# Turning part of the input through DRAM and VectorE instead of TensorE in an attention and MLP kernel, and ScalarE's order at the end of attention

## The chip, the core and the metric

The kernel runs on one core of a Trainium2 chip. The metric is the device time of one execution in microseconds (us). The engines are called as in the profile: PE is TensorE, DVE is VectorE, ACT is ScalarE, POOL is GpSimd, SP is SyncE. Each has its own instruction stream, and they wait for each other by semaphores. SP and ACT issue DMAs on queues of their own.

## The reference

```python
def attention(x, qkv, o_proj, gamma, beta):            # x: 4 x 2048 x 512, f32
    x_norm = (x - mean) / sqrt(var + 1e-5) * gamma + beta
    q, k, v = x_norm @ qkv[:, :512], x_norm @ qkv[:, 512:1024], x_norm @ qkv[:, 1024:]
    scores = where(causal, q @ k.T / sqrt(512), -inf)
    return softmax(scores) @ v @ o_proj + x

def ffn(x, w1, w3, w2, wr):                            # x: 8192 x 512
    gates, indices = top_2(softmax(x @ wr.T)), normalised
    h = silu(silu(x @ w1.T) @ w3.T) @ w2.T
    out = zeros; for k in 0, 1: out[indices[:, k]] += gates[:, k] * h
    return out                                         # only rows 0 to 7 are ever added to

x = layernorm(x + attention(x, ...))
x = layernorm(x + ffn(x, ...))
```

## The kernel before

Every product of matrices is split: each f32 operand is kept as a high part of type fp32r and a low part that is the rest, and PE adds three products (high by high, high by low, low by high: lines 351 to 353). So each operand, when it comes to be used, costs one rounding on ACT or DVE and one subtraction on DVE.

Before the batches the kernel folds the weights: m = Wq Wk^T and wvo = Wv Wo. Then a score is x m x^T, with g = x m in the place of q, and the values are v = x wvo.

The four batches are done one after the other, each in 16 tiles of 128 queries. Four tiles are a group, so a batch has 4 groups. For a group of queries the kernel needs x, normalised and turned (columns of x on partitions, so that x can be contracted over). In detail:

- x is loaded in pairs of tiles (xin, eight pairs in a batch). DVE takes mean and variance (line 897), POOL makes scale and shift of them (509 to 514), ACT normalises in place (641).
- PE turns it: four 128x128 products with the identity (line 1262, psum<-ident,xin) fill one bank of PSUM. These four are called a unit here. A group has four units, numbered 0 to 3; two belong to a pair.
- ACT applies gamma and beta on the way out of PSUM (line 625, affine, two steps of 128x256 to a unit), DVE splits the result into xt_hi (915) and xt_lo (917).
- In the third tile of a group (k = 2 in the code, so tiles 2, 6, 10) PE makes v and g of the group that follows (project_v, project_g); ACT and DVE split them (v_hi 663, v_lo 927, g_hi 638, g_lo 923). For group 0 of the next batch this is done in tile 15.

Within a tile t PE makes the scores of tile t + 1, turns the probabilities of tile t (line 1326, or, in the tiles 8 to 14, which the code calls FAR, by way of DRAM: SP stores them to p_scratch and loads them in pieces of 32 columns, and DVE turns blocks of 32x32 with stream transposes, line 942, pt_f), and attends (product with v). ACT makes the exponentials (679) and pt_hi (696), DVE takes row maxima (946), pt_lo (934) and the residual (965, tok). Behind a tile, DVE, POOL and ACT do two layer norms (norm_behind: ACT line 641, tok). The turns of x stand between these: units 0 and 1 of the next group in a group's first tile, units 2 and 3 in its third.

After attention come 16 FFN groups of 512 rows. x1, the result of attention, comes from DRAM in pieces of 32 columns (x_in, line 361) and is turned on DVE (1095), so this part uses the same way as the FAR tiles. ACT computes silu (820, 821) and DVE splits (1149, 1153: h_lo). A routing chain of small steps on DVE and POOL (1158 to 1202) runs beside it.

The order on each engine is written out by hand, one function `tile` for each engine; nothing plans it. The batches run in a hardware loop that holds the last tiles of one batch and the first PEELED tiles of the next, so a row of the program order stands for the same place in batches 1, 2 and 3.

## Time and profile before

| | |
|---|---|
| median of 3 runs | 1636.56 us (1636.28 to 1636.81) |
| the profiled execution | 1635.72 us, of which the span of the trace is 1633.9 |
| PE busy | 1615.7 us, 99% of the span |
| weight loads of PE, beside it | 1335.6 us, 82% |
| DVE busy | 885.7 us, 54% |
| ACT busy | 681.0 us, 42% |
| POOL busy | 283.8 us, 17% |
| DMA | 136.64 MB, 84 GB/s in the mean |
| chain that ended last | PE 80%, issue 10%, DVE 4%, ACT 2%, POOL 2% |

Times in the trace count from the start of the span. A busy time adds the spans of single instructions, and matmuls overlap in the array, so that PE busy says that PE always had an instruction in it and not how fast it went; how far apart instructions start says that. The wait of an instruction stands in brackets behind it with the instruction that ended it.

### The profile page before, as it was taken

What the parts mean: (1) busy time and instruction counts of PE and PEld (TensorE: products, weight loads), DVE (VectorE), ACT (ScalarE), POOL (GpSimd) and SP (SyncE); (2) the same over time, 40 slices, a digit from 0 to 9 for tenths busy, and PEclk for the clock granted to TensorE, in tenths of its full rate; (3) what the DMA queues carried; (4) which work ended last, traced back from release to release, by engine and by line L of the source; (5) the groups of instructions that cost most, each with busy time, mean ns of one, the idle gap of its engine ahead of it and who ended that gap; (6) DMA issues with size and microseconds to landing.
All of it is one profiled execution on the core that took longest, in us unless ns stands there. A gap on an engine that the chain in (4) does not pass through costs nothing.

```text
span 1633.9 us, 23601 instructions
## 1 busy us (share of the span) xinstructions
PE 1615.7 (99%) x7591; PEld 1335.6 (82%) x7591; DVE 885.7 (54%) x2296; ACT 681.0 (42%) x1301; POOL 283.8 (17%) x491
## 2 busy tenths in 40 slices
PE   9999999999999999999999999999999999999998
PEld 7888888888888888888888888888878888888886
DVE  5564645565364555455455545545565656556563
ACT  5443433353343344343333434343344444444442
POOL 1120201121120112121101212010131221212211
PEclk9999999999999999999999999999999999999999
DMA  4111625321154432123535123253664313223100
GB/s 161 59 61 52 155 76 139 100 94 56 60 136 104 113 94 95 54 91 107 134 85 123 61 76 104 78 138 97 157 133 63 51 26 51 37 40 51 26 0 8
DMA packets 365766, 136.64 MB, mean 84 GB/s; under 512 B 317008, under 2 KB 321104, under 8 KB 365664
## 3 DMA queue, kind: packets, MB, share of 16 engines
q1 hardware_dynamic: 354768, 116.48, 28.5%
q10 hardware_dynamic: 10896, 18.90, 3.6%
q8 instruction: 53, 0.87, 0.2%
q14 instruction: 49, 0.40, 0.1%
HBM read 79.73 MB, written 55.59 MB: 83 GB/s over the span
## 4 chain that ended last, share of the span: by engine, by line
PE 80%; issue 10%; DVE 4%; ACT 2%; POOL 2%; DMA 1%; ACTq 0%; POOLq 0%; SPq 0%; DVEq 0%
PE psum L351 25%; PE psum L353 25%; PE psum L352 25%; PE psum L1326 1%; PE psum L1262 1%; PE psum L1437 1%; PE psum L1436 1%; POOL rstd L512 1%; PE psum L1445 1%; PE psum L1444 1%; DVE pt_lo L934 1%; ACT affine L625 1%; ACT tok L641 0%; DMA raw<-in_wk_t 0%; DVE xt_hi L915 0%
## 5 line engine op out<-in xcount | busy, mean ns | idle before, releaser
L351 PE MATMUL psum<-xt_hi,g_hi 128*128 128x512 f32 (+3 forms) x640 | 237.5, 371 | 0.4 <-DVE g_lo L923 0.4
L353 PE MATMUL psum<-xt_lo,g_hi 128*128 128x512 f32 (+3 forms) x640 | 229.6, 359 | 0.0
L352 PE MATMUL psum<-xt_hi,g_lo 128*128 128x512 f32 (+3 forms) x640 | 229.3, 358 | 0.0
L351 PE MATMUL psum<-v_hi,pt_hi 128*128 128x512 f32 x544 | 220.8, 406 | 6.2 <-DVE pt_lo L934 3.9
L353 PE MATMUL psum<-v_lo,pt_hi 128*128 128x512 f32 x544 | 212.8, 391 | 0.0
L352 PE MATMUL psum<-v_hi,pt_lo 128*128 128x512 f32 x544 | 212.7, 391 | 0.0
L509 POOL TENSOR_TENSOR var_eps<-meanvar,eps 128x2 f32<-128x2 f32 (+1 forms) x97 | 18.9, 195 | 1005.4 <-DVE meanvar L901 1004.3
L946 DVE TENSOR_REDUCE rowmax<-psum 128x1 f32<-128x512 f32 (+3 forms) x160 | 97.1, 608 | 149.1 <-PE psum L353 147.7
L820 ACT ACTIVATE act_f<-psum 128x512 f32<-128x512 f32 x128 | 76.7, 599 | 199.7 <-PE psum L353 199.1
L641 ACT ACTIVATE tok<-tok,shift,rstd 128x512 f32<-128x512 f32 x128 | 97.5, 809 | 104.1 <-POOL shift L514 103.8
L590 POOL TENSOR_TENSOR expo<-euler,shifted 128x32 f32<-128x32 f32 x16 | 86.9, 5429 | 282.1 <-DVE shifted L1163 282.1
L696 ACT ACTIVATE pt_hi<-pt_f 128x512 fp32r<-128x512 f32 (+2 forms) x96 | 55.4, 578 | 191.0 <-DVE pt_f L942 190.4
L351 PEld LDWEIGHTS psum<-xt_hi,g_hi 128*128 128x128 f32 x640 | 121.1, 189 | 17.1 <-issue 0.7
L352 PEld LDWEIGHTS psum<-xt_hi,g_lo 128*128 128x128 f32 x640 | 120.7, 189 | 15.9
L353 PEld LDWEIGHTS psum<-xt_lo,g_hi 128*128 128x128 f32 x640 | 120.3, 188 | 15.9
L351 PEld LDWEIGHTS psum<-v_hi,pt_hi 128*128 128x128 f32 x544 | 102.2, 188 | 34.6 <-DVE pt_lo L934 11.3
L353 PEld LDWEIGHTS psum<-v_lo,pt_hi 128*128 128x128 f32 x544 | 102.2, 188 | 22.6
L352 PEld LDWEIGHTS psum<-v_hi,pt_lo 128*128 128x128 f32 x544 | 102.4, 188 | 18.3
L679 ACT ACTIVATE probs<-psum,bias 128x512 f32<-128x512 f32 (+3 forms) x157 | 97.1, 623 | 28.5 <-DVE bias L953 12.4
L927 DVE TENSOR_TENSOR v_lo<-psum,v_hi 128x512 fp32r<-128x512 f32 x64 | 44.1, 689 | 119.5 <-ACT v_hi L663 119.5
L923 DVE TENSOR_TENSOR g_lo<-psum,g_hi 128x512 fp32r<-128x512 f32 x64 | 44.3, 692 | 118.7 <-ACT g_hi L638 118.7
L351 PE MATMUL psum<-wvo_hi,h_hi 128*128 128x512 f32 x256 | 101.7, 397 | 2.0 <-DVE h_lo L1153 2.0
(149 smaller groups left out, 3400.6 us busy)
## 6 DMA issues: line engine op xcount, KB each, us to landing
xin<-in_x ACTq DMA_DIRECT2D x64, 256.0 KB, 2.8
tok<-in_x SPq DMA_DIRECT2D x64, 256.0 KB, 2.7
x_scratch<-tok SPq DMA_DIRECT2D x64, 256.0 KB, 2.2
out_dram<-tok SPq DMA_DIRECT2D x64, 256.0 KB, 2.3
p_scratch<-probs SPq DMA_DIRECT2D x64, 256.0 KB, 2.0
probs<-p_scratch SPq DMA_DIRECT2D x256, 64.0 KB, 2.5
x_in<-x_scratch SPq DMA_DIRECT2D x64, 256.0 KB, 4.3
p_scratch<-probs SPq DMA_DIRECT2D x16, 192.0 KB, 1.9
```

The source lines that it names most:

```text
L351: pe.matmul(o, ws, ms, start=first, stop=False, skip_group_check=True)
L352: pe.matmul(o, w_lo, ms, start=False, stop=False, skip_group_check=True)
L353: return pe.matmul(o, ws, m_lo_, start=False, stop=last, skip_group_check=True)
L509: pool.tensor_tensor(var_eps[:, a:z], meanvar[:, a:z, 1], eps[:, o], ALU.add).then_inc(rooted, 1)
L590: pool.tensor_tensor(expo[:], euler[:], shifted[:], ALU.pow).then_inc(exp_ready, 1)
L641: return act.activation(o, y, ACT.Identity, bias=shift[:, slot:slot + 1], scale=rstd[:, slot:slot + 1])
L679: act.activation(probs[:, at:at + w], psum[:, c, 0:w], ACT.Exp, bias=bias[:, t % 2:t % 2 + 1], scale=SCALE, accum_out=sums4[:, t % 2, c:c ...
L696: act.activation(pt_hi[:, n % 2, 0:w], turned_, ACT.Copy).then_inc(pt_hi_ready, 1)
L820: act.activation(act_f[:, n % 2, :], psum[:, bank, :], ACT.Silu)
L923: dve.tensor_tensor(g_lo[:, j, :], psum[:, j, :], g_hi[:, j, :], ALU.subtract).then_inc(g_ready, 1)
L927: dve.tensor_tensor(v_lo[:, tile, :], psum[:, turn_bank(v_use(tile)), :], v_hi[:, tile, :], ALU.subtract).then_inc(v_ready, 1)
L946: return dve.tensor_reduce((rowmax if chunks(t) == 1 else rowmax4)[:, c:c + 1], psum[:, c, 0:width(t, c)], AX.X, ALU.max)
```

## The change

Two things are changed.

First, ten of the 16 groups of x no longer go over PE: group 3 of batch 0 and groups 1, 2 and 3 of the other batches. ACT normalises a pair as before; SP stores it to a new array in DRAM (xn_scratch) and loads the group back from there in 16 DMAs of 64 KB in pieces of 32 columns (load_xq, into xt_b). DVE turns each quarter with a stream transpose of 128x512 (turn_xq, xt_b to xt_a), ACT applies gamma and beta to it (affine_x, xt_a back to xt_b), and DVE splits it (split_xq). xt_a and xt_b lie in the same memory as xt_hi and xt_lo. PE waits for all four quarters ahead of the first product of v of such a group. The pairs of x are normalised in another order and at other tiles (pair_at, ORDER), most of them in the last tiles of the batch before, and most loads of x pairs move from ACT's queue to SP's. Group 1 is loaded by SP in tile 15, group 2 at the end of tile 2, group 3 at the end of tile 5. Group 3 is turned and split on DVE in tile 6's projection, which is the projection of group 2.

Second, ACT's order at the end of the last batch: pt_hi of tile 15's third chunk stands ahead of norm_behind(13), and norm_behind(15) behind the four silus of FFN group 0, which is now written out ahead of the loop over the other groups.

```diff
@@ helpers @@
+        EARLY = (6, 7)
+        FIRST_ORDER = (0, 1, 2, 3, 6, 7, 4, 5)
+        ORDER = (2, 3, 4, 0, 1, 5, 6, 7)
+        FIRST_PE_GROUPS = 3
+        def in_dram(first, g):
+            return g >= (FIRST_PE_GROUPS if first else 1)
+        def pair_at(b, t, first, last):
+            if first:
+                pair = {0: 3, 1: 6, 2: 7, 3: 4, 4: 5}.get(t)
+                return None if pair is None else (b, pair, True)
+            if t < PEELED:
+                pair = {1: 6, 3: 7}.get(t)
+                return None if pair is None else (b, pair, False)
+            pair = {7: 2, 9: 3, 10: 4, 12: 0}.get(t)
+            return None if pair is None or last else (b + 1, pair, False)
@@ SP @@
+            def store_xn(b, pair, first=False):
+                sp.wait_ge(x_normed, normed_before(b, pair, first) + 1)
+                sp.dma_start(pair_rows(xn_scratch, b, pair), x_pair(pair, first)).then_inc(xn_stored, DMA)
+            def load_xq(b, g, parts=range(DC)):
+                rows_of = xn_scratch[bass.ds(b * S + g * (GROUP * P), GROUP * P), :].rearrange("(t j) (c q i) -> q j c t i", j=LANES, q=QUADRANTS, i=LANES)
+                for c in parts:
+                    for q in range(QUADRANTS):
+                        sp.dma_start(xt_b[q * LANES:(q + 1) * LANES, c, columns(g)].rearrange("j (t i) -> j t i", i=LANES),
+                                     rows_of[q][:, c]).then_inc(xq_loaded[g], DMA)
...
+                    if t == TILES - 1:
+                        sp.wait_ge(scores_ready, b * CHUNKS + CHUNKS)
+                        load_xq(b + 1, 1)
...
+                if t == 2 and before:
+                    store_xn(b, 6)
+                    load_xq(b, 2)
+                if t == 5:
+                    sp.wait_ge(xn_stored, stored_with(b, 7) * DMA)
+                    load_xq(b, 3)
@@ ACT @@
+            def affine_x(b, g, c):
+                act.wait_ge(xq_turned, dram_groups_before(b, g) * DC + c + 1)
+                act.activation(xt_b[:, c, columns(g)], xt_a[:, c, columns(g)],
+                               ACT.Identity, bias=beta_sb[:, c:c + 1], scale=gamma_sb[:, c:c + 1]).then_inc(affine_ready, 1)
...
                 if t == TILES - 1 and last:
                     split_w13(2 * (GROUP - 1))
+                    turn_probs(b, t, 2)
                 if t == TILES - 1:
                     norm_behind(b, t - 2)
...
                     for j in range(1, GROUP):
                         project_v(b, GROUP * (g + 1) + j)
+                        if g == 0 and before and j < GROUP - 1:
+                            for part in (2 * j - 2, 2 * j - 1):
+                                affine_x(b, 2, part)
...
             norm_behind(B - 1, TILES - 2)
-            norm_behind(B - 1, TILES - 1)
-            with act.Fori(0, NG - 1) as i:
+            group(0, False, behind=True)
+            with act.Fori(1, NG - 1) as i:
                 group(i, False)
@@ DVE @@
+            def turn_xq(b, g, c):
+                dve.wait_ge(xq_loaded[g], (b + 1 if g == GROUPS - 1 else b) * (DC * LOADS))
+                dve.transpose(xt_a[:, c, columns(g)], xt_b[:, c, columns(g)]).then_inc(xq_turned, 1)
+            def split_xq(b, g, c):
+                n = (b * GROUPS + g) * XUNITS + c + 1
+                dve.wait_ge(affine_ready, 1 + n)
+                dve.tensor_copy(xt_hi[:, c, columns(g)], xt_b[:, c, columns(g)]).then_inc(xt_hi_ready, 1)
+                dve.wait_ge(xt_hi_ready, n)
+                dve.tensor_tensor(xt_lo[:, c, columns(g)], xt_b[:, c, columns(g)], xt_hi[:, c, columns(g)],
+                                  ALU.subtract).then_inc(xt_ready, 1)
...
+                if g == 1 and before and k in (0, 2):
+                    split_xq(b, 2, k)
+                    split_xq(b, 2, k + 1)
...
                     split_v(b, GROUP * (g + 1))
+                    if g + 2 == GROUPS - 1:
+                        for part in range(DC):
+                            turn_xq(b, g + 2, part)
+                        for part in range(DC):
+                            split_xq(b, g + 2, part)
                     split_g(b, g + 1)
                     for j in range(1, GROUP):
                         split_v(b, GROUP * (g + 1) + j)
+                        if g == 0 and before and j < GROUP - 1:
+                            for part in (2 * j - 2, 2 * j - 1):
+                                turn_xq(b, 2, part)
@@ PE @@
-                if more and k == 0:
-                    turn_x(b, g + 1, 0)
+                on_pe = not before and not in_dram(True, g + 1)
+                if on_pe and k == 0:
+                    turn_x(b, g + 1, 0, first=True)
...
                 if more and k == 2:
+                    if in_dram(not before, g + 1):
+                        pe.wait_ge(xt_ready, 1 + (b * GROUPS + g + 2) * XUNITS)
                     project_v(b, GROUP * (g + 1))
```

On PE, at the end of tile 2's scores in batches 1 to 3 (the scores of tile 3, then the first product of v of group 1), there stood before:

```order
L351 MATMUL psum<-xt_hi,g_hi 128x512
L352 MATMUL psum<-xt_hi,g_lo 128x512
L353 MATMUL psum<-xt_lo,g_hi 128x512
L1255 REGISTER_ALU
L1257 REGISTER_ALU
L1262 MATMUL psum<-ident,xin 128x128 x4
L351 MATMUL psum<-wvo_hi,xt_hi 128x512
L352 MATMUL psum<-wvo_hi,xt_lo 128x512
L353 MATMUL psum<-wvo_lo,xt_hi 128x512
```

and there stands now:

```order
L360 MATMUL psum<-xt_hi,g_hi 128x512
L361 MATMUL psum<-xt_hi,g_lo 128x512
L362 MATMUL psum<-xt_lo,g_hi 128x512
L360 MATMUL psum<-wvo_hi,xt_hi 128x512
L361 MATMUL psum<-wvo_hi,xt_lo 128x512
L362 MATMUL psum<-wvo_lo,xt_hi 128x512
```

The unit of x has gone, and the products follow each other.

On DVE, in the projection of tile 2 in batches 1 to 3 (v_lo are the low parts of v, tok the residual of tile 2, pt_lo probabilities of tile 3), there stood before:

```order
L923 TENSOR_TENSOR g_lo<-psum,g_hi 128x512 x4
L927 TENSOR_TENSOR v_lo<-psum,v_hi 128x512 x3
L965 SCALAR_TENSOR_TENSOR tok<-psum,rinv,tok 128x512
L945 REGISTER_ALU
L946 TENSOR_REDUCE rowmax<-psum 128x1
L934 TENSOR_TENSOR pt_lo<-psum,pt_hi 128x512
```

and there stands now:

```order
L1092 TENSOR_TENSOR v_lo<-psum,v_hi 128x512
L1064 STREAM_TRANSPOSE xt_a<-xt_b 128x512 x2
L1092 TENSOR_TENSOR v_lo<-psum,v_hi 128x512
L1064 STREAM_TRANSPOSE xt_a<-xt_b 128x512 x2
L1092 TENSOR_TENSOR v_lo<-psum,v_hi 128x512
L1130 SCALAR_TENSOR_TENSOR tok<-psum,rinv,tok 128x512
L1110 REGISTER_ALU
L1111 TENSOR_REDUCE rowmax<-psum 128x1
L1099 TENSOR_TENSOR pt_lo<-psum,pt_hi 128x512
```

The four turns of group 2 have come between the three splits of v; ACT's affine steps stand in the same way between its v_hi.

On ACT, at the end of the last batch's attention (tok are the layer norms behind a tile, wvo_hi a rounding of FFN weights, act_f and h_hi the silus of FFN group 0), there stood before:

```order
L707 ACTIVATE wvo_hi<-xin 128x512 x2
L641 ACTIVATE tok<-tok,shift,rstd 128x512 x2
L696 ACTIVATE pt_hi<-psum 128x512 x2
L817 ACTIVATE x1t_hi<-x1t_f 128x512 x4
L641 ACTIVATE tok<-tok,shift,rstd 128x512 x4
L851 UNCONDITIONAL_BRANCH
L851 ISA
L820 ACT_TABLE_LOAD
L820 ACTIVATE act_f<-psum 128x512
L821 ACTIVATE h_hi<-psum 128x512
```

and there stands now:

```order
L840 ACTIVATE wvo_hi<-xin 128x512 x2
L829 ACTIVATE pt_hi<-psum 128x512
L773 ACTIVATE tok<-tok,shift,rstd 128x512 x2
L829 ACTIVATE pt_hi<-psum 128x512
L962 ACTIVATE x1t_hi<-x1t_f 128x512 x4
L773 ACTIVATE tok<-tok,shift,rstd 128x512 x2
L965 ACT_TABLE_LOAD
L965 ACTIVATE act_f<-psum 128x512
L966 ACTIVATE h_hi<-psum 128x512
```

One pt_hi has come ahead of a norm, and one norm of the two ahead of the silus has gone from there; the load of the function table stands once, ahead of the loop.

## Rows read from the trace of the kernel before

**Rows 1.** The page, parts 1 and 2: busy time of each engine; granted clock by slice.

```profile
PE 1615.7 (99%) x7591; PEld 1335.6 (82%) x7591; DVE 885.7 (54%) x2296; ACT 681.0 (42%) x1301; POOL 283.8 (17%) x491
...
PEclk9999999999999999999999999999999999999999
```

**Rows 2.** The waits of PE: us in total, times, longest us.

```profile
PE psum L351 <- DVE pt_lo L934: 3.9, 9, 1.4
...
PE psum L351 <- DVE h_lo L1153: 2.0, 2, 1.5
...
PE psum L1326 <- ACT probs L679: 0.5, 3, 0.2
```

**Rows 3.** Groups by line and shape, PE: the transposes of x.

```profile
L1262 PE MATMUL psum<-ident,xin 128*128 128x128 f32 x256 | 38.6, 273 | 1.5 <-ACT affine L625 1.0
```

**Rows 4.** Timeline of PE, tile 2 of batch 1: start us, us, instruction.

```profile
357.65 0.39 PE L352 MATMUL psum<-xt_hi,g_lo 128*128 128x512 f32 x1
357.88 0.39 PE L353 MATMUL psum<-xt_lo,g_hi 128*128 128x512 f32 x1
358.11 0.60 PE L1262 MATMUL psum<-ident,xin 128*128 128x128 f32 x4
...
358.78 0.39 PE L352 MATMUL psum<-wvo_hi,xt_lo 128*128 128x512 f32 x1
```

**Rows 5.** Timeline of PE, attention of tile 4 of batch 1.

```profile
400.58 0.40 PE L353 MATMUL psum<-v_lo,pt_hi 128*128 128x512 f32 x1
401.37 0.50 PE L351 MATMUL psum<-v_hi,pt_hi 128*128 128x512 f32 x1 [0.39 <-DVE pt_lo L934]
```

**Rows 6.** Timeline of DVE at the same place.

```profile
399.19 0.69 DVE L917 TENSOR_TENSOR xt_lo<-affine,xt_hi 128x512 fp32r<-128x512 f32 x1
...
400.89 0.42 DVE L934 TENSOR_TENSOR pt_lo<-psum,pt_hi 128x256 fp32r<-128x256 f32 x1
```

**Rows 7.** Groups by line and shape: a stream transpose, and a normalisation of x.

```profile
L641 ACT ACTIVATE xin<-xin,shift,rstd 128x512 f32<-128x512 f32 x64 | 48.6, 807 | 42.7 <-POOL shift L514 42.7
...
L1095 DVE STREAM_TRANSPOSE x1t_f<-x_in 128x512 f32<-128x512 f32 x64 | 41.5, 687 | 0.0
```

**Rows 8.** Timeline of SP's DMA queue, tiles 12 to 15 of batch 0.

```profile
287.93 5.33 SPq L416 DMA_DIRECT2D probs<-p_scratch  x8
...
300.00 0.46 SPq L431 DMA_DIRECT2D tok<-in_x  x1
```

**Rows 9.** Source view of the x_in loads' line: ns min/median/max, first and last start.

```profile
L361 SPq DMA_DIRECT2D x_in<-x_scratch x64: 585/1188/3205, 1183.3 to 1531.3; - x64
```

**Rows 10.** DMA issues: KB each, median us to landing.

```profile
probs<-p_scratch SPq DMA_DIRECT2D x256, 64.0 KB, 2.5
```

**Rows 11.** Timeline of DVE, tile 15 of batch 0, tile 2 of batch 1.

```profile
322.01 0.43 DVE L915 CAST xt_hi<-affine 128x512 fp32r<-128x512 f32 x1 [2.54 <-ACT affine L625]
...
374.15 0.69 DVE L923 TENSOR_TENSOR g_lo<-psum,g_hi 128x512 fp32r<-128x512 f32 x1 [6.11 <-ACT g_hi L638]
...
380.95 0.69 DVE L927 TENSOR_TENSOR v_lo<-psum,v_hi 128x512 fp32r<-128x512 f32 x1 [2.03 <-ACT v_hi L663]
...
386.39 0.69 DVE L927 TENSOR_TENSOR v_lo<-psum,v_hi 128x512 fp32r<-128x512 f32 x1 [2.03 <-ACT v_hi L663]
...
389.02 0.69 DVE L934 TENSOR_TENSOR pt_lo<-psum,pt_hi 128x512 fp32r<-128x512 f32 x1 [0.59 <-ACT pt_hi L696]
```

**Rows 12.** Timeline of ScalarE, then PE, at the end of that tile 2.

```profile
385.76 0.60 ACT L663 ACTIVATE v_hi<-psum 128x512 fp32r<-128x512 f32 x1 [2.12 <-PE psum L353]
...
389.86 0.47 PE L351 MATMUL psum<-v_hi,pt_hi 128*128 128x512 f32 x1
```

**Rows 13.** Timeline of ScalarE, end of attention and start of the FFN.

```profile
1199.01 1.52 ACT L641 ACTIVATE tok<-tok,shift,rstd 128x512 f32<-128x512 f32 x2 [3.95 <-POOL shift L514]
1200.44 1.06 ACT L696 ACTIVATE pt_hi<-psum 128x512 fp32r<-128x512 f32 x2
...
1216.01 1.28 ACT L820 ACT_TABLE_LOAD   x1
```

More of the change, by code:

```diff
@@ L431, in tile @@
                 sp.dma_start(tok[:, slot, :], x[bass.ds(b * S + t * P, P), :]).then_inc(res_loaded[slot], DMA)
+                if t < PEELED and before:
+                    if t == 0:
+                        store_xn(b, 5)
+                        next_pair(b, 6, behind=5)
+                    if t == 3:
+                        next_pair(b, 7, behind=6)
+                    if t == 5:
+                        store_xn(b, 7)
+                if not before:
+                    if t == 1:
+                        sp.wait_ge(fold_done, DC)
+                        for n in EARLY:
+                            sp.dma_start(x_pair(n, True), pair_rows(x, 0, n)).then_inc(x_early_loaded[n - EARLY[0]], DMA)
+                    if t == 3:
+                        store_xn(b, 6, first=True)
+                    if t == 4:
+                        store_xn(b, 7, first=True)
+                if t >= PEELED and not last:
+                    if t == 7:
+                        load_pair(sp, b + 1, 2)
+                    if t == TILES - 1:
+                        sp.wait_ge(scores_ready, b * CHUNKS + CHUNKS)
+                        load_xq(b + 1, 1)
                 if t in FAR:
@@ L534, in tile @@
                 pool.tensor_tensor(y, y, y, ALU.add).then_inc(res_doubled, 1)
-                if k == 3 and g + 2 < GROUPS:
-                    norm_x(b, 2 * (g + 2))
-                if k == 3 and g + 2 == GROUPS and not last:
-                    norm_x(b + 1, 0)
+                slot = pair_at(b, t, not before, last)
+                if slot and at_middle(t, not before):
+                    norm_x(*slot)
                 if t == TILES - 2 and not last:
@@ L547, in tile @@
                 if t == TILES - 1 and not last:
-                    norm_x(b + 1, 2)
-                if k == 0 and g + 1 < GROUPS:
-                    norm_x(b, 2 * (g + 1) + 1)
+                    norm_x(b + 1, 5)
+                if slot and not at_middle(t, not before):
+                    norm_x(*slot)
             def batch(b, last):
@@ L751, in tile @@
                     turn_probs(b, TILES - 1, 0)
-                if k == 3 and g + 2 < GROUPS:
-                    norm_x(b, 2 * (g + 2))
-                if k == 3 and g + 2 == GROUPS and not last:
-                    norm_x(b + 1, 0)
+                slot = pair_at(b, t, not before, last)
+                if slot and at_middle(t, not before):
+                    norm_x(*slot)
                 if t and t < TILES - 2:
@@ L761, in tile @@
                     project_v(b, GROUP * (g + 1))
+                    if slot and at_projection(t, not before):
+                        norm_x(*slot)
+                    if g + 2 == GROUPS - 1:
+                        for part in range(DC):
+                            affine_x(b, g + 2, part)
                     project_g(b, g + 1)
@@ L821, in silu, with group @@
                 act.activation(hi, psum[:, bank, :], ACT.Silu).then_inc(done, 1)
-            def group(i, last):
+            def group(i, last, behind=False):
                 for n in range(DC):
@@ L831, in group @@
                     silu(n, n, h1_hi[:, n, :], h1_hi_ready)
+                if behind:
+                    norm_behind(B - 1, TILES - 1)
                 if not last:
@@ L998, in tile @@
                     turn_probs(b, t, 1)
-                if more and k == 0:
+                on_pe = not before and not in_dram(True, g + 1)
+                slot = pair_at(b, t, not before, last)
+                if on_pe and k == 0:
                     split_x(b, g + 1, 0)
@@ L1023, in tile @@
                         split_probs(b, t, c)
-                if k == 3 and g + 2 < GROUPS:
-                    norm_x(b, 2 * (g + 2))
-                if k == 3 and g + 2 == GROUPS and not last:
-                    norm_x(b + 1, 0)
+                if slot and at_middle(t, not before):
+                    norm_x(*slot)
                 if t == TILES - 2 and not last:
@@ L1036, in tile @@
                 if t == TILES - 1 and not last:
+                    for part in range(DC):
+                        turn_xq(b + 1, 1, part)
                     split_x(b + 1, 0, 3)
@@ L1049, in tile @@
                     split_probs(b, t, 3)
+                if t == TILES - 1 and not last:
+                    split_xq(b + 1, 1, 2)
+                    split_xq(b + 1, 1, 3)
                 if t == TILES - 2:
@@ L1055, in tile @@
                     split_wr()
+                if on_pe and k == 2:
+                    split_x(b, g + 1, 3)
                 if more and k == 2:
-                    split_x(b, g + 1, 3)
                     split_v(b, GROUP * (g + 1))
+                    if slot and at_projection(t, not before):
+                        norm_x(*slot)
+                    if g + 2 == GROUPS - 1:
+                        for part in range(DC):
+                            turn_xq(b, g + 2, part)
+                        for part in range(DC):
+                            split_xq(b, g + 2, part)
                     split_g(b, g + 1)
```

201 lines of the change are left out of this document (132 added, 69 removed).

## The prediction

> **What bounds the kernel now.** I read the page's first two parts, then the waits of PE, then PE's groups by shape, and last the timelines of single stretches, PE first and then whoever ends its waits. The reader is to see that PE is the bound nearly everywhere: it is busy for 1615.7 of 1633.9 us at a granted clock of nine tenths or more in every slice [rows 1], the 2.4 GHz level. Its waits are few and short: 3.9 us for pt_lo in nine waits, 2.0 us for h_lo in two, 0.5 us for probs in three [rows 2]. So the time can fall only by what PE no longer has to stream, and by those waits; and the change costs something only where it makes PE wait anew.
>
> **What PE loses.** 256 transposes of x stand on PE [rows 3]; a unit is four of them. The change takes ten of the 16 groups of four tiles from PE (group 3 of batch 0, groups 1 to 3 of batches 1 to 3), so 40 units or 160 transposes. A transpose lasts 273 ns [rows 3], but that is not what it costs. Two 512-column matmuls in a stream start 0.23 us apart (357.65 and 357.88). A unit starts at 358.11, where the next matmul would have started, and the second matmul behind it starts at 358.78 [rows 4]. Without the unit that second matmul would start 0.23 us after 358.11, so a unit costs 0.67 - 0.23 = 0.44 us. 40 x 0.44 = **17.6 us**.
>
> The Trainium skill, "TensorE: Matmul & The Clock Gate", Part 4: PE-mode transpose, puts a 128x128 transpose at about 275 ns in a kernel's context, because the access latency dominates; 160 of them would be an estimate of 44 us. The trace agrees with it as a duration and not as a cost, since four of them and the restart of the stream take 0.44 us.
>
> **What the same move takes from PE's waits.** In tile 4 of a batch PE starts a matmul at 400.58 and the next at 401.37: 0.79 - 0.23 = 0.56 us lost, of which the row counts 0.39 as the wait [rows 5]. It ends with pt_lo at 400.89, which on DVE stands behind the split of a unit of x, whose second half runs from 399.19 for 0.69 us [rows 6]. In the changed kernel that split stands behind pt_lo. Three batches: 1.7 us at most; I take 1.4, since the row maximum and the two small steps between them stay. Batch 0 keeps its turn there. Of the 3.9 us for pt_lo [rows 2], 1.4 belong to the end of attention and 4 x 0.39 to tile 4; the other 0.9 us in four waits lie in tile 8, again behind a split of x that goes. The three waits for probs (0.5 us) lie in tile 1, where a normalisation of x on ScalarE stands ahead of the exponentials; it moves to far tiles. Each wait costs some 0.17 us more than its row (0.56 against 0.39), so these seven are worth up to 0.9 + 0.5 + 1.2 = 2.6 us and at least nothing, if something else ends there next. I take 1.8.
>
> **The end of attention.** ScalarE does norm_behind(13) from 1199.01 for 1.52 us and only then pt_hi at 1200.44 [rows 13], which PE waits for through pt_lo for 1.4 us, the longest of that kind [rows 2]. The change puts that pt_hi first. Behind the loop ScalarE does both norms and at 1216.01 a load of its function table for 1.28 us ahead of the first silu [rows 13]; the two h_lo waits of 2.0 us [rows 2] come from the silus' lateness. One norm now stands behind the four silus, 1.52 us less in front of them. What is late next is DVE's routing chain, which stands ahead of the last h_lo and waits for POOL; it moves forward with PE. Sum 3.4 us; bounds 1.4 (only the first) and 3.9 (with three restarts at 0.17). The 14 table loads that go from the FFN loop save nothing, since PE doesn't wait for ScalarE in it [rows 2].
>
> **What the new path costs.** Per group: 16 DMAs of 64 KB on SP's queue, four stream transposes on DVE of 0.69 us (the nearest row has the same shape [rows 7]), four affine steps of 128x512 on ScalarE, priced at 0.81 us by the normalisation of the same shape [rows 7], and four splits as before, whose cost is not new. DVE gains 40 x 0.69 = 28 us on 885.7 [rows 1], over a span of 1600: it has the room, the question is only where.
>
> - The load. The trace has its like: eight loads of probs of 64 KB in the same 32-column pieces hold SP's queue for 5.33 us [rows 8], 0.67 us each, and land 2.5 us after issue [rows 10]. 16 of them: 10.7 + 2.5 = 13.2 us. The other near row is the x_in loads of the FFN, of four times the size, which hold the queue for 0.59 to 3.2 us each, 1.19 in the middle [rows 9]; a quarter of the longest is 0.80 us, so 15.3 us for a group. I take the first, of the same size. Group 1's load is issued from about 301 (SP's last issue before it is at 300.00 [rows 8]; the load waits for the last scores of the batch) and DVE comes to its turns when it falls idle at 319.5, the start of the 2.54 us in front of 322.01 [rows 11]. 301 + 13.2 = 314.2: five us to spare, and three even by 0.80. The four turns take 2.7 us of those 2.54 us, so the split behind them is hardly late. Groups 2 and 3 are loaded at the ends of tiles 2 and 5 on SP, and turned behind a product of v of the projections that follow: for group 2 most of a projection lies between, for group 3 the attention of tile 6. Cost nothing, hidden under PE's work there; if that cover were too short, DVE's turn would wait and with it every split queued behind it, then PE. Behind the loads on SP stand residual loads and stores of tiles, none of which PE waits for within a load's time.
> - Group 3's turns and splits, 4 x 0.69 + 4 x 1.1 = 7.2 us, stand on DVE between the split of v and the first split of g, where it now idles 6.11 us [rows 11]. One us late there; PE needs that bank only in the next product of v, 3 us later. Nothing.
> - Group 2's turns stand between three splits of v, of which the first is at 380.95 and the last at 386.39 [rows 11], 2.7 us apart, with two turns and two affine steps in each of the first two gaps. Two turns behind the first split end at about 382.9, so the second affine step ends at 383.8, while ScalarE's next v_hi was due at 383.0: the second split is 0.7 late. The second gap repeats it on top: ScalarE's last v_hi, at 385.76 until now [rows 12], starts at 387.2, and the third split is 1.4 us late, at 387.8. Queued behind it on DVE are the residual, a row maximum and pt_lo of tile 3, now at 389.02 [rows 11] after an idle 0.59; it comes at about 389.7, ends at 390.4, and PE, which starts that attention at 389.86 [rows 12], starts at 390.6. So 0.7 us a batch, **2.1 us** in three. Bounds: nothing (if ScalarE and DVE catch up within pt_lo's idle 0.59) and the whole lateness, 3 x 1.4 = 4.2.
> - PE's new wait for all four units before the first product of v: with the above it is met in group 1 well ahead; in group 2 the last two splits stand in tile 6 and end about half a us before PE comes. Nothing, but this is the tightest place.
>
> **The sum.** 17.6 + 1.4 + 1.8 + 3.4 - 2.1 = 22.1 us. The profiled execution took 1635.7 us (span 1633.9) and becomes 1613.6; the runs' median, 1636.56, lies 0.8 above it: **1614**. With every bound at its worst (0 for the tile-4, tile-8 and tile-1 waits, 1.4, 4.2) it is 17.6 + 1.4 - 4.2 = 14.8, so 1622; at its best 17.6 + 1.7 + 2.6 + 3.9 = 25.8, so 1611. Some places of a unit have a wait of their own in front of it, which goes as well, so I let the likeliest case run from 1608 to 1622.
>
> **Rivals.**
> 1. The new chain is late where PE now waits on it. DVE turn, ScalarE affine, DVE split pass through two engines in order, each with other work between; the half us in tile 6 speaks for it, the five us at the loads against. At 1 us for nine groups the gain falls to 13: 1623, and at 1.5 us to 1628.
> 2. A transpose is worth its whole duration: 160 x 0.273 = 43.7 us [rows 3], and with the rest of the sum 1636.6 - 48.2 = 1588. Against it stand the 0.44 us of rows 4, which hold for every plain place in the timeline. The Trainium skill's rule above gives the same time. It would be so if the restart of the stream behind a unit cost more at the places next to turns of probabilities.
> 3. Slower: SP's queue is held per DMA as long as by the dearer row, not by the size of the transfer. From the issue at 301 to the point where a late turn makes PE stand still there are 18.5 us to DVE's idle time and 2.6 behind it, less 2.5 for landing: 18.6 us for 16 issues, and I take the same for the other two places. At p us each, a group costs PE 16p - 18.6. Nine groups eat the 22 us when 16p = 21, so from p = 1.3; at 1.4 us they cost 34 us: 1648, slower. x_in's longest 3.2 us speaks for it, the 0.67 of equal loads against.
> The Trainium skill, "VectorE: DVE Perf Modes", The three transpose paths, warns that a plain DMA copy that does the transpose by strides is 19 times slower than the transposing path, which would be this rival many times over. The loads here move pieces of 32 columns and leave the turn within a block to DVE, and for that form the trace shows the 0.67 us.
> 4. No change: PE's new wait for a group's four units averages 2.2 us in the ten groups, and the 22 us come back as that wait, 1636. The half us in tile 6 would have to be wrong by four times its size.
>
> **Chances.** The sum 0.70; rival 1 0.21; rival 2 0.02; rival 4 0.03; rival 3 0.04. A measurement of this kernel can tell 0.2% (3.3 us) from no change. Faster 0.93, same 0.03, slower 0.04. The range, 1608 to 1625, takes the sum's own and the nearer half of rival 1.
>
> **What would show it.** Right: 96 transposes of x on PE, at the same clock; no pt_lo wait over 0.4 us at the end of attention and no h_lo wait over 0.5; a new wait of PE for pt_lo of about 0.7 us in tile 3 of batches 1 to 3; loads of xt_b landing about 13 us after their first issue. Wrong: PE waiting for xt_lo at its first product of v of a group, DVE's stream transposes waiting for a DMA, or a median over 1625.

## The result, and the profile after

The changed kernel takes 1611.96 us in the median of 4 runs (1611.88 to 1613.45), the kernel before, run beside it, 1636.68 (1636.28 to 1636.86). The ratio is 0.9851, 95% interval 0.9834 to 0.9869: 24.7 us less, where 1614 was predicted and 22.1 us less. The profiled execution took 1613.45 us, its span is 1611.5.

The busy times and the granted clock of the changed kernel answer to [rows 1]; the second fence has PE's transposes of x, DVE's stream transposes and ScalarE's affine steps of the new path (busy us, mean ns), which answer to [rows 3, 7]:

```profile
PE 1595.9 (99%) x7431; PEld 1322.3 (82%) x7431; DVE 907.8 (56%) x2336; ACT 652.3 (40%) x1247; POOL 282.3 (18%) x491
...
PEclk9999999999999999999999999999999999999999
```

```profile
L764 ACT ACTIVATE xt_b<-xt_a,beta_sb,gamma_sb 128x512 f32<-128x512 f32 x40 | 29.7, 809 | 13.8 <-DVE xt_a L1064 13.8
...
L1064 DVE STREAM_TRANSPOSE xt_a<-xt_b 128x512 f32<-128x512 f32 x40 | 25.1, 679 | 0.0
...
L1448 PE MATMUL psum<-ident,xin 128*128 128x128 f32 x96 | 14.9, 279 | 0.0
```

160 transposes have gone from PE. PE is as full as before (a time with two matmuls under way counts once in its busy time), at the same clock. Its waits now, answering to [rows 2] (us in total, times, longest):

```profile
PE psum L360 <- DVE pt_lo L1099: 2.7, 7, 0.5
...
PE psum L360 <- DVE raw_lo L1022: 1.8, 1, 1.8
PE psum L360 <- DVE tok L1130: 1.6, 4, 0.4
...
PE psum L360 <- DVE h_lo L1339: 0.2, 1, 0.2
```

The long waits at the end of attention are gone; three waits for pt_lo are new (tile 3, 0.45 us each) and three more (tile 5, 0.32 each); the seventh is tile 4 of batch 0, which keeps its turn. The wait for raw_lo is the start of the program: the weights come by DMA, and how late they come differs from run to run. In the eight traces taken of the changed kernel and its variants the first product of g starts between 32.7 and 35.9 us after the span's start (before: 33.5; this one: 35.1). In four of the eight, this one among them, PE ran near the 1.2 GHz level for some 3 us behind its wait there (here a granted clock of 0.66 from 9.7 to 12 us and of 0.53 from 12 to 14); these four are the latest, 34.8 us or more against 34.1 or less. So two executions can differ by up to 3 us for a reason that has nothing to do with the change; the two medians of the changed kernel, 1611.96 and 1613.15 us, differ by 1.2. The sums below leave that stretch out.

The time between the first matmuls of successive products of g (psum<-xt_hi,m_hi in PE's timeline) divides the program. The one of group 0 and the one of group 1 of batch 1, changed kernel (start us, us, instruction; in the kernel before they start at 320.53 and 366.52):

```profile
320.24 0.48 PE L360 MATMUL psum<-xt_hi,m_hi 128*128 128x512 f32 x1
...
363.81 0.39 PE L360 MATMUL psum<-xt_hi,m_hi 128*128 128x512 f32 x1
```

So 43.57 us where there were 45.99. All stretches in which something changed, in us:

| stretch (to the product of g of ...) | before | after | difference |
|---|---|---|---|
| group 1, batches 1, 2, 3 (tile 15 to tile 2) | 45.99, 46.02, 46.04 | 43.57, 43.57, 43.57 | -7.4 |
| group 2, batches 1, 2, 3 (tile 2 to 6) | 60.90, 60.91, 60.91 | 58.98, 58.95, 59.01 | -5.8 |
| group 3, batches 0 to 3 (tile 6 to 10) | 80.35, 80.57, 80.55, 80.33 | 78.49, 78.81, 79.10, 78.50 | -6.9 |
| from there to the FFN's first product | 114.01 | 112.23 | -1.8 |
| from there to PE's last product | 418.96 | 416.95 | -2.0 |
| the other stretches together | | | -0.3 |

That is 24.1 us, and 1.7 us were lost at the start of this one execution.

### The profile page after: what moved, and what is told of

Same layout as the page of the kernel before. It is cut to its first block, busy times and chain, and to the rows that moved or that the text cites. A ratio compares the mean times of both kernels' runs of the same rounds, so it can differ in the third digit from the quotient of the medians.

```text
span 1611.5 us, 23795 instructions
## 1 busy us (share of the span) xinstructions
PE 1595.9 (99%) x7431; PEld 1322.3 (82%) x7431; DVE 907.8 (56%) x2336; ACT 652.3 (40%) x1247; POOL 282.3 (18%) x491
## 4 chain that ended last, share of the span: by engine, by line
PE 82%; issue 11%; POOL 3%; DVE 2%; ACT 1%; DMA 0%; POOLq 0%; SPq 0%; DVEq 0%; ACTq 0%
PE psum L360 26%; PE psum L362 25%; PE psum L361 25%; POOL rstd L648 1%; PE psum L1512 1%; PE psum L1626 1%; PE psum L1625 1%; PE psum L1633 1%; PE psum L1634 1%; POOL expo L725 1%; PE psum L1448 1%; ACT tok L773 1%; DVE pt_lo L1099 0%; DMA raw<-in_wk_t 0%; ACT pt_hi L829 0%
## 5 line engine op out<-in xcount | busy, mean ns | idle before, releaser
L362 PEld LDWEIGHTS psum<-v_lo,pt_hi 128*128 128x128 f32 x544 | 102.1, 188 | 22.1
L360 PE MATMUL psum<-wvo_hi,xt_hi 128*128 128x512 f32 x256 | 99.9, 390 | 0.0
```

Of the source, the lines that this page charges most:

```text
L360: pe.matmul(o, ws, ms, start=first, stop=False, skip_group_check=True)
L362: return pe.matmul(o, ws, m_lo_, start=False, stop=last, skip_group_check=True)
```

## The experiments

The results are compared with the changed kernel: 1611.96 us above, and 1613.15 us (1611.27 to 1613.39, 5 runs) when it was run once more, beside the last three experiments. Against the kernel before, every ratio below is outside of 1 by more than its interval.

**The changed kernel again.** No edit. 

> The changed kernel itself once more, beside the others of this call, as the mark that they are compared with. All theories: 1612, within 1.5 us, on account of the start of the program, where the weights' loads came 1.7 us later in one trace than in the other.

1613.15 us, ratio 0.9849 (0.9836 to 0.9863). As expected; a difference of one us between medians says nothing here by itself, and the traces decide.

**ScalarE's order alone.**

```diff
 (kernel before, ACT)
                 if t == TILES - 1 and last:
                     split_w13(2 * (GROUP - 1))
+                    turn_probs(b, t, 2)
...
+                if behind:
+                    norm_behind(B - 1, TILES - 1)
...
-            norm_behind(B - 1, TILES - 1)
-            with act.Fori(0, NG - 1) as i:
+            group(0, False, behind=True)
+            with act.Fori(1, NG - 1) as i:
```

> The kernel before with the second part of the change alone (ScalarE's order at the end of attention). Theory: the two parts don't touch each other, and this one takes away the 1.4 us wait for pt_lo and most of the 2.0 us for h_lo with their restarts: 3.4 to 3.9 us off the kernel before, 1633. Rival: DVE's routing chain, or POOL's exponentials ahead of it, ends at the same time anyway, and only the first wait goes: 1.5 us, 1635.

1632.72 us against 1636.47 of the kernel before beside it, ratio 0.9978 (0.9969 to 0.9987): 3.75 us. The theory holds; in the one trace the stretch to the FFN is 1.0 us shorter and the FFN 2.0 us. That is less than the medians give; in this trace PE waits 0.30 us for pt_lo in tile 14, which it does in the trace of neither kernel.

**The norm back ahead of the silus.**

```diff
-            group(0, False, behind=True)
+            norm_behind(B - 1, TILES - 1)
+            group(0, False)
```

> The changed kernel with the norm of the last tile put back ahead of the silus of FFN group 0 (the rest of the change kept, pt_hi early and the table load out of the loop). Theory: of the tail's gain some 2 us belong to this move; 1613.5 to 1614. Rival: the silus wait for POOL and DVE in any case and the gain is that of the early pt_hi alone: 1612.0, no difference.

1615.55 us (1614.95 to 1616.29), 2.4 us over the changed kernel's second run and 3.6 over its first. In the trace the FFN to PE's last product takes 418.81 in place of 416.95 us, so 1.9 us belong to this move, and the stretch before it is the same (112.25). The theory's 2 us hold; its 1613.5 to 1614 started from the lower of the two medians. The timeline of ScalarE in this variant shows the second norm ahead of the table load:

```profile
1193.57 1.52 ACT L773 ACTIVATE tok<-tok,shift,rstd 128x512 f32<-128x512 f32 x2 [2.53 <-POOL shift L650]
1195.10 1.28 ACT L965 ACT_TABLE_LOAD   x1
```

In the changed kernel the first silu follows the first norm and the load at once, and the norm stands behind the fourth silu:

```profile
1189.86 1.52 ACT L773 ACTIVATE tok<-tok,shift,rstd 128x512 f32<-128x512 f32 x2 [5.02 <-POOL shift L650]
1191.40 1.28 ACT L965 ACT_TABLE_LOAD   x1
1192.69 0.60 ACT L965 ACTIVATE act_f<-psum 128x512 f32<-128x512 f32 x1
...
1201.48 1.51 ACT L773 ACTIVATE tok<-tok,shift,rstd 128x512 f32<-128x512 f32 x2
```

The norm cost PE more than its own 1.52 us: it waited 2.53 us for POOL's shift, with the silus queued behind it, so that the first silu starts at 1196.4 and not at 1192.7, 4 us later counted from the FFN's first product. PE felt 1.9 of these.

**PE's transposes put back, with nothing behind them.**

```diff
 (changed kernel, PE)
+            def turn_ident():
+                for k in range(4):
+                    pe.transpose(psum[:, XBANK, k * P:(k + 1) * P], ident[:], ident[:])
...
+                if idle and k == 0:
+                    turn_ident()
...
+                if idle and k in (0, 2):
+                    turn_ident()
...
+                    if idle and k == 2 and c == chunks(t) - 1:
+                        turn_ident()
```

> The changed kernel with 40 units of four 128x128 identity products put back on PE at the 40 places where the units of x stood; nothing reads them and PE waits for nothing more. It prices PE's streaming alone. Theory: a unit costs 0.44 us, so 17.6 us over the changed kernel's 1612.0, a little less where PE waits just behind a unit: 1628 to 1630. Rival (a transpose is worth its whole duration of 0.27 us): 43 us, 1655. If the gain came from the waits that went with the move and not from the streaming, it stays under 1620.

1629.50 us (1628.72 to 1631.34): 16.4 and 17.5 us over the two medians of the changed kernel, as the theory had it; both rivals are refuted. The transposes are there, with the duration that they had in the kernel before:

```profile
L1453 PE MATMUL psum<-ident 128*128 128x128 f32 x160 | 24.0, 272 | 0.0
```

The stretches of group 1, which have four units each and no other difference, take 45.37 us in all three batches: (45.37 - 43.57) / 4 = 0.45 us for a unit. Those of group 2 grow by 1.5 only, since the units of tile 4 delay PE where it would have waited in tile 5 anyway: 0.2 of the 0.56 us that are lost there stay, while the wait of tile 3 stays at 0.45 us. So most of the gain of the move is the streaming of the units, at 0.45 us and not at 4 x 0.272 = 1.09 us.

**Affine steps spread, splits of tile 4 moved.**

```diff
 (changed kernel; ACT, then DVE)
-                        if g == 0 and before and j < GROUP - 1:
-                            for part in (2 * j - 2, 2 * j - 1):
-                                affine_x(b, 2, part)
+                        if g == 0 and before:
+                            affine_x(b, 2, j - 1)
...
+                if t == 3 and before:
+                    affine_x(b, 2, 3)
...
-                if g == 1 and before and k in (0, 2):
-                    split_xq(b, 2, k)
-                    split_xq(b, 2, k + 1)
+                if g == 1 and before and k == 2:
+                    split_xq(b, 2, 2)
+                    split_xq(b, 2, 3)
...
+                if t == 5 and before:
+                    split_xq(b, 2, 0)
+                    split_xq(b, 2, 1)
```

> The changed kernel with two moves against the waits that it brought in tiles 3 and 5 of batches 1 to 3: ScalarE's affine steps of group 2 stand one behind each of three products of v and the fourth in tile 3, in place of two by two; DVE's first two splits of group 2 stand behind the statistics of tile 5 in place of ahead of those of tile 4. Theory: PE's wait for pt_lo in tile 3 comes from v_hi behind two affine steps (0.45 us in the trace, 0.6 lost), the one in tile 5 from a norm that is late because DVE's statistics stand behind two splits (0.32 in the trace, 0.48 lost); both go, 3 x 1.1 = 3.2 us at most, 3 x 0.9 = 2.7 with what was there before: 1609. Rival: the waits come from DVE being full there, whatever the order, and they move to the next tile: 1611.5 to 1612.5.

1609.30 us (1608.94 to 1610.79), ratio 0.9837 to the kernel before. The stretches of group 2 take 58.03, 58.02 and 58.02 us, 0.93 to 0.99 us less each, 2.9 in all, and both waits have gone from the trace: the theory holds. The two moves were made together; which of them took which wait is read from the places, in the next section.

**The last chunk of tiles 8 and 12 first.** The same kernel, and on ScalarE pt_hi of the last chunk of tiles 8 and 12 ahead of the exponentials that stood before it.

```diff
+                    first_far = t in FAR and k == 0
-                    if c >= 2 and c < chunks(t) and not (t == TILES - 1 and last and c == 2):
+                    if c >= 2 and c < chunks(t) and not (t == TILES - 1 and last and c == 2) and not (first_far and c == chunks(t) - 1):
                         turn_probs(b, t, c)
+                    if first_far and c == chunks(t) - 2:
+                        turn_probs(b, t, c + 1)
                     if c < n_next:
                         exp(b, t + 1, c)
```

> The kernel with ScalarE's affine steps spread and DVE's splits moved (1609.3 before) and one thing more: in tiles 8 and 12 pt_hi of the last chunk stands ahead of the exponentials of the next tile's last but one chunk on ScalarE. Theory: the wait of 0.3 us that stayed in tiles 8 and 12 after the splits of x had gone comes from this order (pt_hi starts when the 0.69 us of the exponentials ends); eight places at 0.3: 2.4 us, 1607. Rival: pt_hi waits for DVE's stream transpose in the first place, which itself waits for the product before, and only the last 0.1 us is ScalarE's: 1608.5 to 1609.

1605.93 us (1605.41 to 1607.58), ratio to the kernel before 0.9812 (0.9799 to 0.9826): the fastest of all, 7.2 us under the changed kernel beside it. The eight stretches with a tile 8 or 12 are 0.15 to 0.72 us shorter than in the variant before, 3.9 in all. At each of the eight places PE had lost 0.3 us at the wait and 0.1 at the start behind it, 3.3 in all, and loses neither now; the theory had counted the first alone, and the rival is refuted. PE's waits for DVE in it, all of them:

```profile
PE psum L360 <- DVE raw_lo L1026: 2.2, 1, 2.2
PE psum L360 <- DVE tok L1134: 1.6, 4, 0.4
PE psum L360 <- DVE pt_lo L1103: 0.4, 1, 0.4
PE psum L360 <- DVE g_lo L1092: 0.4, 1, 0.4
PE psum L360 <- DVE h_lo L1346: 0.2, 1, 0.2
```

**Twice as many loads of half the size.**

```diff
 (changed kernel, SP)
-                        sp.dma_start(xt_b[q * LANES:(q + 1) * LANES, c, columns(g)].rearrange("j (t i) -> j t i", i=LANES),
-                                     rows_of[q][:, c]).then_inc(xq_loaded[g], DMA)
+                        piece = xt_b[q * LANES:(q + 1) * LANES, c, columns(g)].rearrange("j (t i) -> j t i", i=LANES)
+                        for h in range(2):
+                            sp.dma_start(piece[:, 8 * h:8 * h + 8], rows_of[q][:, c, 8 * h:8 * h + 8]).then_inc(xq_loaded[g], DMA)
...
```

> The changed kernel with each load of xt_b cut into two of 32 KB: the same bytes and pieces, 32 DMAs a group in place of 16. It asks whether SP's queue is held by the DMA or by its size. Theory: by the size; a group's loads hold the queue for about the 9.3 to 9.6 us of the changed kernel's trace, and the time is the same, 1612. Rival (by the DMA, the prediction's third rival): 32 x 0.59 = 19 us, group 1 lands at 322 and DVE's turns at 319.1 wait 2.5 us, which shows as DVE waiting for a DMA and, by the idle 0.94 us and the slack behind it, as up to 1.5 us of PE in each of three batches: 1612 to 1616.

1614.21 us (1613.95 to 1614.77), 1.1 over the changed kernel beside it. On the queue the theory is wrong and the rival right. SP's queue in the changed kernel, then in this one (start us, us held):

```profile
300.72 9.34 SPq L518 DMA_DIRECT2D xt_b<-xn_scratch  x16
```

```profile
299.43 17.20 SPq L520 DMA_DIRECT2D xt_b<-xn_scratch  x32
```

0.58 us a DMA of 64 KB and 0.54 of 32 KB: at these sizes the number of DMAs counts, not the bytes. Yet the loads are nearly early enough even so. DVE comes to its turns of group 1 in batch 1 and waits 0.22 us for them (0.56 and 0.30 in batches 2 and 3, and nowhere else):

```profile
318.10 2.49 DVE L1065 STREAM_TRANSPOSE xt_a<-xt_b 128x512 f32<-128x512 f32 x4 [0.22 <-DMA xt_b<-xn_scratch]
```

Group 1's stretches are the same to 0.04 us, so PE pays nothing there. What is longer is group 3's stretches of batches 1 and 2: 79.90 and 79.97 us against 79.17 and 78.95 in the changed kernel's second run. That is more than the 1.1 us between the medians; this execution had its first product of g 1.0 us earlier. Between two starts 0.5 and 0.7 us more are lost at one place each that the last section comes to, and 0.4 more in tile 8 of batch 1, where PE waits 0.53 us for pt_lo.

The doubled loads delay what is queued behind them on SP. The residual of tile 6 is loaded behind group 3's loads, and POOL's doubling of it, which the next norm's shift follows on POOL, waits for it. The changed kernel, then this one:

```profile
416.54 1.04 POOL L670 TENSOR_TENSOR tok<-tok 128x512 f32<-128x512 f32 x1 [7.46 <-DMA tok<-in_x]
```

```profile
422.60 1.04 POOL L671 TENSOR_TENSOR tok<-tok 128x512 f32<-128x512 f32 x1 [14.74 <-DMA tok<-in_x]
```

ScalarE's norm and the first v_hi of tile 6's projection behind it come 3.6 us later for it, counted from the product of g of group 2. That PE's losses come from this lateness is not shown.

**Every stream transpose twice.**

```diff
 (changed kernel, DVE)
...
+                for again in range(2):
+                    if again:
+                        dve.wait_ge(xq_turned, 2 * (dram_groups_before(b, g) * DC + c) + 1)
+                    dve.transpose(xt_a[:, c, columns(g)], xt_b[:, c, columns(g)]).then_inc(xq_turned, 1)
-                dve.transpose(xt_a[:, c, columns(g)], xt_b[:, c, columns(g)]).then_inc(xq_turned, 1)
...
```

> The changed kernel with each of DVE's stream transposes of x done twice (the second writes the same values), so 2.5 us more on DVE in each of the ten places. Theory: groups 1 and 3 have the room, PE doesn't see it there; in group 2 both gaps between the splits of v get longer by 1.3 us on DVE, ScalarE's last v_hi comes 1.9 us later and so does pt_lo of tile 3: 3 x 1.9 = 5.7 us, 1617 to 1618, with PE's wait of tile 3 at 2.3 us in the trace. Rival (the new chain is tight in every place, the prediction's first rival): 10 x 2.5 = 25 us, 1637. Third: DVE has room in all: 1612 to 1613.

1625.83 us (1625.44 to 1626.68), 12.7 us over the changed kernel beside it. The place is the one that the theory names: group 2's stretches take 63.15, 63.53 and 63.36 us, 4.2 to 4.6 more, group 1's 43.60, 43.82 and 43.53, unchanged to 0.3, group 3's within 0.5. The rival that every place is tight is refuted, but the size is twice what was expected. PE in tile 3 of batch 1:

```profile
388.35 0.77 PE L360 MATMUL psum<-v_hi,pt_hi 128*128 128x512 f32 x1 [3.21 <-DVE pt_lo L1102]
388.91 0.63 PE L361 MATMUL psum<-v_hi,pt_lo 128*128 128x512 f32 x1
389.34 0.63 PE L362 MATMUL psum<-v_lo,pt_hi 128*128 128x512 f32 x1
```

The wait is 3.21 us and not 2.3: the four turns of a gap take 2.79 us where two took 1.30, and ScalarE now idles 0.53 us between its two affine steps, so that each split of v comes 1.4 us later than in the changed kernel, 2.8 in the two gaps, and not 1.9. And behind the wait the matmuls start 0.43 us apart in place of 0.23. The same stretch in windows (busy us by engine, PEclk is the granted clock):

```profile
383.00:385.00 2.00, 2.00 (x18) 1.88 (x16) 1.39 (x3) 1.36 (x2) 0.00 (x0) 1.00 0.00 0
385.00:388.30 3.30, 0.13 (x2) 0.00 (x0) 2.51 (x5) 1.24 (x3) 0.00 (x0) 0.95 0.00 0
388.30:389.50 1.20, 1.15 (x3) 0.99 (x4) 1.00 (x6) 0.55 (x2) 0.00 (x0) 0.50 0.06 14
389.50:391.20 1.70, 1.70 (x6) 1.31 (x5) 1.66 (x6) 0.57 (x4) 0.28 (x2) 0.50 0.00 0
391.20:393.00 1.80, 1.80 (x9) 1.49 (x8) 1.36 (x6) 0.65 (x1) 1.42 (x6) 0.95 0.00 0
```

After 3.2 us without a matmul PE ran at 0.50, the 1.2 GHz level, from 388.3 to past 391.2, and seven matmuls lost 0.2 us each. Wait and clock together make the 13 us.

## Why the prediction was right, and where it was not

**PE's streaming.** 17.6 us were forecast for 40 units at 0.44. The identity products measured 0.45 a unit without waits in the way, 18 us, and 16.4 to 17.5 in the whole. The step is shown right. The Trainium skill's 275 ns ("TensorE: Matmul & The Clock Gate", Part 4: PE-mode transpose) is again the duration (272 ns in that experiment), and again not the price.

**Tile 3.** The mechanism was right, the size forecast for it, 0.7 us a batch, too big. The changed kernel's timelines of DVE, ScalarE and PE around the end of tile 2, answering to [rows 11, 12]:

```profile
378.85 1.30 DVE L1064 STREAM_TRANSPOSE xt_a<-xt_b 128x512 f32<-128x512 f32 x2
381.62 0.69 DVE L1092 TENSOR_TENSOR v_lo<-psum,v_hi 128x512 fp32r<-128x512 f32 x1 [1.48 <-ACT v_hi L796]
...
385.00 0.69 DVE L1092 TENSOR_TENSOR v_lo<-psum,v_hi 128x512 fp32r<-128x512 f32 x1 [1.48 <-ACT v_hi L796]
...
386.73 0.68 DVE L1099 TENSOR_TENSOR pt_lo<-psum,pt_hi 128x512 fp32r<-128x512 f32 x1
```

```profile
379.59 1.52 ACT L764 ACTIVATE xt_b<-xt_a,beta_sb,gamma_sb 128x512 f32<-128x512 f32 x2 [1.38 <-DVE xt_a L1064]
381.01 0.58 ACT L796 ACTIVATE v_hi<-psum 128x512 fp32r<-128x512 f32 x1
382.97 1.52 ACT L764 ACTIVATE xt_b<-xt_a,beta_sb,gamma_sb 128x512 f32<-128x512 f32 x2 [1.38 <-DVE xt_a L1064]
384.39 0.58 ACT L796 ACTIVATE v_hi<-psum 128x512 fp32r<-128x512 f32 x1
```

```profile
387.56 0.47 PE L360 MATMUL psum<-v_hi,pt_hi 128*128 128x512 f32 x1 [0.45 <-DVE pt_lo L1099]
```

The splits of v follow at 3.4 us, as forecast, and not at 2.7, so the last is 1.3 us late, and pt_lo ends when PE has stood for 0.45 us. The matmul starts 0.61 us late, where 0.20 was lost before, so the change costs 0.4 us a batch here and 1.2 in all, not 2.1. When the affine steps were spread the wait went, and the matmul starts 0.31 us behind the one ahead of it, as in the kernel before (0.32).

**Tile 5, the step that failed.** I moved the splits of x behind pt_lo in tile 4, counted the 1.4 us that PE's wait there gives back, and didn't ask what stands behind them on DVE. That the list of the prediction has no such place is the omission. It is the statistics of the norm: DVE, then ScalarE, then PE in the changed kernel:

```profile
396.27 0.42 DVE L1099 TENSOR_TENSOR pt_lo<-psum,pt_hi 128x256 fp32r<-128x256 f32 x1
...
398.13 0.69 DVE L1071 TENSOR_TENSOR xt_lo<-xt_b,xt_hi 128x512 fp32r<-128x512 f32 x1
398.74 1.28 DVE L1044 BATCH_NORM_STATS2 stats<-tok 128x6 f32<-128x512 f32 x2
```

```profile
401.83 1.52 ACT L773 ACTIVATE tok<-tok,shift,rstd 128x512 f32<-128x512 f32 x2 [3.44 <-POOL shift L650]
403.26 0.58 ACT L829 ACTIVATE pt_hi<-psum 128x512 fp32r<-128x512 f32 x1
```

```profile
404.70 0.47 PE L360 MATMUL psum<-v_hi,pt_hi 128*128 128x512 f32 x1 [0.32 <-DVE pt_lo L1099]
```

Both splits stand between pt_lo and the statistics, which start 2.05 us after pt_lo's end; POOL's shift follows, ScalarE sits idle for 3.44 us and then does the norm just as pt_hi becomes due; pt_hi starts at 403.26 when the norm ends. PE's first product starts 0.59 us after the last turn of probs (404.11), where 0.03 is usual, so 0.56 us late; the 0.48 of the expectation above took 0.11 for usual. In the kernel before one split stood there, and the statistics started 0.98 us after pt_lo's end (DVE, then ScalarE; pt_lo is in [rows 6]):

```profile
402.29 1.28 DVE L897 BATCH_NORM_STATS2 stats<-tok 128x6 f32<-128x512 f32 x2
```

```profile
406.80 0.57 ACT L696 ACTIVATE pt_hi<-psum 128x512 fp32r<-128x512 f32 x1
```

There too pt_hi of tile 5 began only as the norm ended, but its pt_lo was over 0.28 us before PE came, at 408.37. So the chain was nearly tight already; the move made it longer, and PE, which has neither the units nor the wait of tile 4 any more, came sooner. In the variant with the splits moved, tile 4's statistics start as pt_lo ends, the norm ends 0.84 us before pt_hi starts, and PE's product follows the turns after 0.03 us. So the gain of tile 4 came back in tile 5, 3 x 0.56 = 1.7 us.

**Tile 8.** "Again behind a split of x that goes" was wrong as a cause. The loss between PE's starts fell from 0.39 to 0.31 us only, because ScalarE's pt_hi stands behind exponentials that wait for DVE's transpose:

```profile
465.33 0.69 ACT L812 ACTIVATE probs<-psum,bias 128x512 f32<-128x512 f32 x1 [1.72 <-DVE pt_f L1107]
...
466.01 0.41 ACT L829 ACTIVATE pt_hi<-pt_f 128x256 fp32r<-128x256 f32 x1
```

The changed order of these two took the wait away in tiles 8 and 12, which shows it.

**Tile 1** is as forecast: the waits for probs have left the list, and group 1's stretches fell by 2.45 us, 1.8 by the units and 0.65 by waits: 0.43 at the wait for probs with the slower start behind it, and 0.18 at the start of the attention just before it.

**The end.** 3.4 forecast, 3.8 found in the two stretches of the trace; with that part alone 3.75 between the medians and 3.0 in the same stretches of its trace. Of this the norm behind the silus is 1.9. What is left of the h_lo waits is 0.24 us.

**The loads.** 0.67 us each was taken from the loads of probs; they took 0.58. The rival that the queue is held by the DMA is right at these sizes, but its point of decision, 1.3 us, is far off, and doubling their number cost PE nothing by way of xt_b. What the prediction passed over is the residual load behind them on SP, for which POOL waits 7.46 us in the changed kernel; no wait of PE comes of it there that the trace shows. Group 3's turns and splits on DVE, priced at nothing, cost nothing that can be told even with the turns doubled (at most 0.5 us a stretch, with the place where PE's loop goes back in it).

**What the sum had at nothing.** In tile 4 of batches 1 to 3 the first unit of x began 0.30 us late, where the trace puts the wait down to the pair that ScalarE normalises, and its second transpose 0.06 us late (transposes start 0.11 us apart, the last turn of probs at 395.61):

```profile
395.39 0.49 PE L1326 MATMUL psum<-ident,probs 128*128 128x128 f32 x3
396.02 0.66 PE L1262 MATMUL psum<-ident,xin 128*128 128x128 f32 x4
```

This went with the units, 1.1 us in three batches. The prediction says that some places of a unit have such a wait, and gives it no price.

So the nearness of 22.1 to the 24.1 us of the stretches is in part luck: the errors have both signs. Too small a gain was forecast for the units (18.0 for 17.6), for the end (3.8 for 3.4), for tiles 4, 1 and 8 together (2.0, 1.3 and 0.3, so 3.6 for 3.2, with tile 8 far below its share) and for the wait just shown (1.1 for nothing), and too large a loss for tile 3 (1.2 for 2.1), 3.2 us in all; 1.7 us were lost in tile 5 that the sum hadn't. That makes 23.6. The half us left is smaller differences of either sign, such as 0.45 us lost once where PE's loop goes back, and isn't settled. The 24.7 us between the medians hold the start of the program as well, which alone moves an execution by more than that.

## What to carry to other kernels

Price what leaves a full engine by the distance between starts with and without it, not by its duration: four transposes of 272 ns were worth 0.45 us. When work is moved past an instruction that the bound engine waits for, follow what then stands behind the moved work as far as the next thing that the bound engine needs, through every engine on the way; both new waits here lay on such a path, and taking them away gave 2.9 us more. And of two instructions on an engine where the first waits for another engine and the second is needed by the bound one, put the second first where the data allow it: that was worth 3.4 us in tiles 8 and 12 and 1.0 to 1.9 at each place at the end of attention.

## What the runs showed of the hardware that was not expected

- SP's queue takes 0.58 us for each DMA of 512 pieces of 128 bytes and 0.54 us for each of 256; halving the size saved 0.04 us. I had priced it by size.
- Behind a wait of 3.2 us PE ran at the 1.2 GHz level for some 3 us, which cost 1.4 us more. The waits of 1.36 and 1.48 us in the kernel before have a granted clock of 1.00 behind them. At the start of the program the changed kernel has such a stretch behind a wait of 1.77 us, and the kernel before with ScalarE's order alone has none behind one of 1.87.
- At the place where PE's loop over the batches goes back to its start (from tile 6 to tile 7) PE can stand idle without waiting for anything that the profile shows. In the kernel before, 0.07 us are lost there between two starts. In the changed kernel it is 0.45 us once; in its second run 0.35 and 0.32; with every stream transpose twice 0.21 and 0.79; with the half loads 0.83 and 1.03, the most of all:

```profile
441.45 0.49 PE L360 MATMUL psum<-xt_hi,g_hi 128*128 128x512 f32 x1 [0.67 <-issue]
```

The two largest are those with twice as many DMAs on SP's queue shortly before, but 0.79 us came with no DMA more than in the changed kernel, so their number alone doesn't set it. The change also moved the place where SP's own loop goes back, from behind tile 2 to behind tile 6, where PE's does. What the idle time is was not tried.
